# Edge-block steps of a graph network: K's bias on VectorE, the Q times K product on GpSimd, head sums one step later

### What does this kernel compute?

```python
def _L0_gnn_ref(x, edge_index, W_qkv, b_qkv, W_ff, b_ff):
    ...
    qkv = x @ W_qkv.T + b_qkv
    ...
    att = jnp.einsum('mhd,mhd->mh', Q[receivers], K[senders]) * INV_SQRT_DK
    seg_max = jax.ops.segment_max(att, receivers, num_segments=N)
    e = jnp.exp(att - jax.lax.stop_gradient(seg_max)[receivers])
    denom = jax.ops.segment_sum(e, receivers, num_segments=N)[receivers]
    attention = jnp.where(denom > 0, e / denom, jnp.zeros_like(e))
    out = jax.ops.segment_sum(attention[:, :, None] * V[senders], receivers, num_segments=N)
    return out.reshape(N, H * DV) @ W_ff.T + b_ff
...
x = _layernorm(x + _L0_gnn_ref(x, edge_index, ...))
# L1: messages embed_table[type][sender] * filter(edge), summed by receiver, concatenated with x, @ W_comb
x = _layernorm(x + _L1_gnn_ref(node_type_100, x, src, dst, ...))
```

### Which lines change?

TensorE no longer starts K's accumulation with a pass of a row of ones against the bias, once for each half of the block. VectorE adds the bias while it reads K from PSUM and writes a new tile, kr, as it already did for Q; with that the bank is free for the next block's transposes. GpSimd multiplies kr and qr one step later, right behind the node sum and ahead of the row gathers of that step, and VectorE reduces the product to head sums at the end of that later step, ahead of the next block's Q and K. The new tile takes room from a filler tile.

```diff
+        def products(b):                       # GpSimd
+            pool.wait_ge(e_q, b + 1)
+            pool.wait_ge(e_kr, b + 1)
+            after(pool, e_att, b)
+            pool.tensor_tensor(prod[:], flat(kr), flat(qr), ALU.mult).then_inc(e_prod, 1)
...
             if inside(g + 3):
                 z_add(g + 3)
             b = g - LEAD
+            if within(b - 1):
+                products(b - 1)
             if within(b) and within(b + 2):
                 receivers(b + 2)
                 senders(b + 2)
...
         def columns(n):                        # TensorE
             par = n % 2
             pe.wait_ge(e_g[par], 64 * (n // 2 + 1))
-            after(pe, e_prod, n)
+            after(pe, e_kr, n)
...
-                if bias:
-                    mm(to[:, t, :], ones_r[:], b_rows[:, o // D, :], start=True, stop=False)
                 for k in range(DC):
-                    mm(to[:, t, :], hi[:, k, e:e + P], w_hi[:, k, o:o + D], start=k == 0 and not bias, stop=False)
+                    mm(to[:, t, :], hi[:, k, e:e + P], w_hi[:, k, o:o + D], start=k == 0, stop=False)
...
+        def k_rows(b):                         # VectorE
+            dve.wait_ge(e_kp, b + 1)
+            after(dve, e_prod, b)
+            dve.tensor_tensor(kr[:], bank(A), b_raw[:, 1:2, :].to_broadcast([P, 2, D]), ALU.add).then_inc(e_kr, 1)
+
         def scores(b):
-            dve.wait_ge(e_kp, b + 1)
-            dve.wait_ge(e_q, b + 1)
-            dve.tensor_tensor(prod[:], ps[:, A, :], flat(qr), ALU.mult).then_inc(e_prod, 1)
             dve.wait_ge(e_prod, b + 1)
...
+            if within(b - 1):
+                scores(b - 1)
             if within(b):
                 q_rows(b)
-                scores(b)
+                k_rows(b)
```

More of the change, by code:

```diff
@@ L207, in build @@
     neg_a, neg_b, run_c, seg_c, ex_c, a_c = (sx(n, [RC, CH]) for n in ("neg_a", "neg_b", "run_c", "seg_c", "ex_c", "a_c"))
-    under_edges = sx("under_edges", [RC, 7 * D])
+    under_edges = sx("under_edges", [RC, 9 * D])
     same_c, next_c, first_c, last_c = (sx(n, [RC, CH]) for n in ("same_c", "next_c", "first_c", "last_c"))
@@ L240, in build @@
     prod = sb("prod", [P, 2 * D])
-    rest = sb("rest", [P, 15 * D])
+    kr = sb("kr", [P, 2, EB])
+    rest = sb("rest", [P, 13 * D])
     s_w = sem("weights_landed")
@@ L329, in build @@
     e_prod = sem("qk_ready")
+    e_kr = sem("k_rows_ready")
     e_att = sem("scores_ready")
@@ L901, in columns, with edge_product @@
             last.then_inc(e_xsp, 1)
-        def edge_product(to, hi, lo, o, bias):
+        def edge_product(to, hi, lo, o):
             for t in range(2):
                 e = t * P
-                if bias:
-                    mm(to[:, t, :], ones_r[:], b_rows[:, o // D, :], start=True, stop=False)
                 for k in range(DC):
-                    mm(to[:, t, :], hi[:, k, e:e + P], w_hi[:, k, o:o + D], start=k == 0 and not bias, stop=False)
+                    mm(to[:, t, :], hi[:, k, e:e + P], w_hi[:, k, o:o + D], start=k == 0, stop=False)
                     mm(to[:, t, :], hi[:, k, e:e + P], w_lo[:, k, o:o + D], start=False, stop=False)
@@ L918, in q_product @@
             after(pe, e_q, b)
-            edge_product(bank(C), xd_hi, xd_lo, 0, False).then_inc(e_qp, 1)
+            edge_product(bank(C), xd_hi, xd_lo, 0).then_inc(e_qp, 1)
         def k_product(b):
@@ L924, in k_product @@
             pe.wait_ge(e_xdc, b + 1)
-            edge_product(bank(A), xs_hi, xs_lo, D, True).then_inc(e_kp, 1)
+            edge_product(bank(A), xs_hi, xs_lo, D).then_inc(e_kp, 1)
         def v_product(b):
@@ L938, in score_chunks @@
             pe.wait_ge(e_att, B)
-            pe.wait_ge(e_prod, B)
+            pe.wait_ge(e_kr, B)
             pe.wait_ge(e_v, 2 * B)
```

### What did one profiled run look like?

One profiled execution on the slowest core, in us unless ns is written; L12 is line 12 of the kernel. 1 busy time (PEld: TensorE's weight loads), 2 busy tenths in 40 slices (PEclk: granted clock), 3 DMA queues, 4 the chain that ended last, 5 costly groups with the idle time before them and its releaser, 6 DMA issues.

```text
span 1078.7 us, 26159 instructions
## 1 busy us (share of the span) xinstructions
PE 1024.7 (95%) x7400; PEld 969.7 (90%) x7400; DVE 928.3 (86%) x2649; ACT 847.4 (79%) x2561; POOL 856.3 (79%) x760
## 2 busy tenths in 40 slices
PE   5889999999999999999999899979999999999993
PEld 4779999999999999999988788859999999999993
DVE  5878888898999898988899898748899999899992
ACT  3877777777776677777798999976888888888883
POOL 5588888888887787788599899746888888888884
PEclk9989999999999999999999999988999999999997
DMA  4876666776666666666566568565666666667641
GB/s 159 298 261 230 237 231 232 229 235 233 227 229 206 204 232 223 232 229 226 188 233 219 193 240 260 205 233 174 177 188 188 198 195 201 200 202 200 203 137 44
DMA packets 121392, 227.30 MB, mean 211 GB/s; under 512 B 33587, under 2 KB 61486, under 8 KB 121184
## 3 DMA queue, kind: packets, MB, share of 16 engines
q1 hardware_dynamic: 104000, 189.54, 52.5%
q0 software_dynamic: 17248, 36.08, 11.6%
HBM read 137.84 MB, written 93.59 MB: 215 GB/s over the span
## 4 chain that ended last, share of the span: by engine, by line
PE 77%; issue 6%; POOL 5%; DVE 4%; ACT 3%; SPq 2%; DMA 1%; DVEq 0%; ACTq 0%; POOLq 0%
PE ps L999 8%; PE ps L910 5%; PE ps L850 5%; PE ps L911 4%; PE ps L912 4%; PE ps L864 4%; PE ps L865 4%; PE ps L866 4%; PE ps L1038 4%; PE ps L871 3%; POOL zin L694 3%; PE ps L1009 2%; PE ps L979 2%; PE ps L1011 2%; PE ps L980 2%
## 5 line engine op out<-in xcount | busy, mean ns | idle before, releaser
L694 POOL TENSOR_TENSOR zin<-xin,bff_row 128x1024 f32<-128x1024 f32 x98 | 232.9, 2377 | 40.2 <-DMA xin<-in_x_dram 17.2
L1488 DVE SCALAR_TENSOR_TENSOR yn<-ps,r,bc 128x256 f32<-128x256 f32 x391 | 169.4, 475 | 51.8 <-PE ps L866 35.3
L871 PE MATMUL ps<-w_mix,zT 128*128 128x256 f32 x780 | 183.3, 386 | 10.3 <-ACT zT L1118 6.2
L871 PEld LDWEIGHTS ps<-w_mix,zT 128*128 128x128 f32 x780 | 145.1, 193 | 31.8 <-ACT zT L1118 8.6
L1133 ACT ACTIVATE junk<-yn 128x256 f32<-128x256 f32 x391 | 157.8, 415 | 5.2 <-DVE yn L1488 5.1
L1460 DVE BATCH_NORM_STATS2 stat<-zin 128x6 f32<-128x256 f32 x391 | 135.5, 409 | 7.4 <-POOL zin L694 5.8
L742 POOL DMA_INDIRECT xd<-in_x_dram,idx x98 | 95.2, 971 | 39.0 <-issue 19.0
L864 PE MATMUL ps<-mix_hi,z_hi 128*128 128x256 f32 x392 | 114.7, 292 | 3.0 <-DVE z_lo L1525 3.0
L748 POOL DMA_INDIRECT xs<-in_x_dram,idx x98 | 93.6, 955 | 29.6 <-issue 29.0
L772 POOL DMA_INDIRECT out_dram<-oe,idx x98 | 97.9, 999 | 24.1 <-issue 20.2
L736 POOL DMA_INDIRECT ty<-in_node_type_dram,src_i x98 | 96.1, 981 | 24.9 <-issue 24.0
(11 more groups left out here) (225 smaller groups left out, 3563.7 us busy)
## 6 DMA issues: line engine op xcount, KB each, us to landing
xin<-in_x_dram SPq DMA_DIRECT2D x97, 512.0 KB, 4.4
out_dram<-on SPq DMA_DIRECT2D x97, 512.0 KB, 2.9
xd_o<-xdT SPq DMA_DIRECT2D x49, 256.0 KB
v_o<-vT SPq DMA_DIRECT2D x49, 256.0 KB
v<-v_o SPq DMA_DIRECT2D x49, 256.0 KB, 2.6
xd<-xd_o SPq DMA_DIRECT2D x49, 256.0 KB, 3.8
abc<-a_o SPq DMA_DIRECT2D x196, 64.0 KB, 2.7
sbc<-same_o SPq DMA_DIRECT2D x49, 128.0 KB, 3.1
```

The lines of the kernel that those rows point to most:

```text
L694: pool.tensor_tensor(z, xx, bb, ALU.add).then_inc(n_z, 1)
L871: last = mm(ps[0:np_, half(g, j), (j % 2) * D:(j % 2 + 1) * D], zT[:, g % 2, k, j * P:j * P + np_], w_mix[:, k, :], start=k == 0, stop=k = ...
L1488: last = dve.scalar_tensor_tensor(out=yn[0:np_, q, j * D:(j + 1) * D], in0=ps[0:np_, half(g, j), (j % 2) * D:(j % 2 + 1) * D], scalar=r1[0 ...
```

### How long did it take before?

| | |
|---|---|
| median of 3 runs | 1075.42 us (1075.24 to 1076.83) |
| profiled execution | 1080.35 us, span 1078.7 us |
| TensorE matmul busy | 1024.7 us (95%), 7400 instructions |
| VectorE busy | 928.3 us (86%) |
| ScalarE busy | 847.4 us (79%) |
| GpSimd busy | 856.3 us (79%) |
| chain that ended last | TensorE 77%, issue 6%, GpSimd 5%, VectorE 4%, ScalarE 3% |

### Did it help?

New time over old: 1.0382, so slower.

The changed kernel takes 1117.74 us (1116.41 to 1118.08, 4 runs) against 1075.6 us for the kernel before: the ratio is 1.0382, 95% interval 1.0368 to 1.0395, or 41 us more (40 to 42). The profiled execution has a span of 1116.4 us.

What follows compares the result with a forecast made beforehand. GpSimd's stream was taken to bound the changed kernel at 10.27 us a step: 49 x (10.27 - 9.18) = 53 us more, less 8 to 12 for absorbed waits, about 43 us more, so 1119 us, likely 1098 to 1134.

Steps and rivals of the forecast that it cites:

- GpSimd's step would go from 8.99 to 10.27 us: Edge-block steps: GpSimd's stream, gaps before gathers included, takes 8.99 us; the new multiplication adds 1.28, making 10.27 a step.
- From 49 x (10.27 - 9.18) = 53 us, 8 to 12 would come off: Over 49 blocks, 53 us more, less 8 to 12 for waits absorbed around a clock dip and the phase's start.
- the 13.9 us of waits for TensorE: GpSimd's gathers wait for TensorE 13.9 us in all, cited in support of the waits that its stream absorbs.
- Once the lead is used up, every engine would run at GpSimd's pace: Edge-block steps: gathers feed the block two steps on, so GpSimd's multiplication can't be put off; 10.27 us a step.
- The two passes are worth 0.24 us a step, hidden behind GpSimd: Edge-block steps: without two rank-one passes TensorE alone needs 8.94 us instead of 9.18, below GpSimd's 10.27.
- The sum of 11.7 us: TensorE's saving from the two rank-one passes, over all 49 blocks: 11.7 us.
- The rival, 1064 us if the gaps are room: GpSimd's multiplication fills the 0.30 us gaps, about 1.6 us a step; TensorE's saving stands, 1064 us; faster given 9%.
- VectorE's work stays the same in sum: Edge-block steps: on VectorE an addition of the same shape replaces the multiplication of 0.69 us; busy 91.23 of 100 us.

### Why was the prediction right?

**The main cause is that GpSimd's stream was full, and the product made it longer.** In the edge-block steps its node sum, five or six indirect gathers and their gaps of 0.30 us need 8.99 us, where TensorE needed 9.18. The change put a product of 1296 ns between them. Over the 47 steps from the first edge-block step to the last one with row gathers, the stream took 436.9 us before and 483.2 us after, 9.30 and 10.28 a step. The node sums that open and follow these steps, before and then after:

```profile
72.11 2.38 POOL L694 TENSOR_TENSOR zin<-xin,bff_row 128x1024 f32<-128x1024 f32 x1
509.03 2.41 POOL L694 TENSOR_TENSOR zin<-xin,bff_row 128x1024 f32<-128x1024 f32 x1
...
71.80 2.39 POOL L696 TENSOR_TENSOR zin<-xin,bff_row 128x1024 f32<-128x1024 f32 x1
555.02 2.41 POOL L696 TENSOR_TENSOR zin<-xin,bff_row 128x1024 f32<-128x1024 f32 x1
```

A multiplication of 1289 ns at the same place that nothing reads or waits for, in the otherwise unchanged kernel, made it 35 us slower (1114.51 us); the change made it 41 us slower (1117.74). With the same change but the product on VectorE the kernel took 1077.09 us, where the kernel before took 1077.68 alongside.

- *GpSimd's step would go from 8.99 to 10.27 us.* Right: three steps in a row took 30.87 us, 10.29 each. The reading that made it so was to count the gaps ahead of the gathers as the gathers' own. They didn't fill: the gaps of 0.30 us were as long with the product in the stream.
- *From 49 x (10.27 - 9.18) = 53 us, 8 to 12 would come off, for waits that a clock dip leaves and for the start of the phase.* The total was right, 53 - 41 = 12 us, but its parts were not worked out, and that they came to this is partly luck. Those steps hold 46 products and not 49, as the first has none, and the last three products fall behind the last row gathers: 4 us less. The 46 added 46 x 1.29 = 59 us, the stream grew by 46.3, so 13 were absorbed. GpSimd's idle time in these steps fell by as much, from 83.6 to 70.4 us. Starting from 9.18 instead of 8.99 had already taken off 47 x 0.19 = 9 of these 13, so the waits absorb only 4 us beyond it, and the 13.9 us of waits for TensorE are in the main the same time counted again. The last 5 us are TensorE's lead, in the next point.
- *Once the lead is used up, every engine would run at GpSimd's pace.* Right in the steady steps. The lead and the end of the phase were given no size of their own. TensorE's last block started 11.5 us after GpSimd's stream of row gathers had ended before (520.5 and 509.03 us) and 6.3 us after it now (561.3 and 555.02), so the stream grew by 46 and the phase by 41. With the unread multiplication it was 1.2 us (556.1 and 554.86). The difference, 5.2 us, is a term that the prediction left out: the last block's transposes wait for the product, head sums, Q rows and K rows, one after the other. It makes up most of the 6 us between 35 and 41.
- *The two passes are worth 0.24 us a step, hidden behind GpSimd.* Right for the step: with 65 of GpSimd's 98 gathers of node types left out, all those of the edge-block steps, TensorE's step was 8.95 us with the change and 9.18 without (medians). Hidden: with the passes put back beside GpSimd's product the kernel took 1120.01 us, 1.0383 of the kernel before as timed alongside, against 1.0382 for the change. The sum of 11.7 us was too high. With those gathers left out, the kernel took 1065.8 us with the change and 1072.19 without it, some 7 us between them. Two of TensorE's steps in the second half of the phase, 9.39 and 9.96 us long without the change, took 10.97 and 10.79 with it, which takes back 2.4 us; what lengthened them stays open.
- *The rival, 1064 us if the gaps are room.* It fell, as the gaps stayed. That the changed kernel without those type gathers took nearly this, 1065.8 us, doesn't bear it out: 6 us of the way there come from leaving the gathers out, as the kernel before without them took 1072.19.
- *VectorE's work stays the same in sum.* Right: it was busy 83.04 us of 100, 8.5 us in a step of 10.29, after 91.23 of 100, 8.4 us in a step of 9.18, and two operations that read K out of PSUM, the old product and the new sum, take 692 and 680 ns.

The Trainium skill, "Perfetto Trace Analysis", Identifying the Most-Contended Engine, takes the engine with the highest occupancy for the bottleneck, and judges TensorE by other measures than its matmul time. Here the trace disagrees for GpSimd: in the steps that it sets, its occupancy is 85.70%, below TensorE's weight loads at 88.48%; it is found by having no waits for other engines.

### What carries over to other kernels?

Before work is moved to an engine, add up one period of its stream with the gaps that recur whatever its neighbours do, and hold that against the period of the engine that sets the pace; a busy share of 80% was 98% of the step here (8.99 of 9.18 us). An extra instruction that nobody reads, with the same operands in kind, tests such a move on its own: it costs a few lines and separates the instruction's length from the waits that a handover brings. If the room on the receiving engine is smaller than the instruction, take work off it first: here the same change gave 7 us when two thirds of the gathers of node types were left out.

### What was not expected of the hardware?

- A GpSimd multiplication of 128x512 elements took 1046 ns when both operands were the same 256-wide row, read twice, and 1289 to 1296 ns with two tiles of 512. One that is half as wide, 128x256, was tried with VectorE multiplying the other half. It took 0.71 to 0.76 us in the ten blocks in which VectorE's half did not run beside it, 0.97 to 1.01 us in 33 of the other 39, and 912 ns on average.
- With the product on VectorE, its multiplication, which reads both inputs from SBUF, stretched GpSimd's gather beside it: 1.40 instead of 0.95 us at 413.97 us, with VectorE's instruction at 413.85. So it was in 47 of the 49 blocks (1.23 to 1.47 us); in the other two the gather had begun first and took 0.97 us. Those 0.45 us account for 9.45 - 8.99 us of GpSimd's step in that kernel. In 12 blocks the multiplication began while GpSimd was at its node sum, and took 0.85 to 2.01 us itself instead of 0.68. The old multiplication, with one operand in PSUM, did nothing of the kind: in the same steps of the kernel before, all but three of some 250 gathers took 0.95 to 0.97 us. The Trainium skill, "SBUF — State Buffer", Who interferes with whom, has it that a VectorE instruction with two SBUF inputs contends with a GpSimd instruction that reads SBUF. These gathers and the two half products agree with that. The same section of the Trainium skill also reports that `tensor_tensor` did not stall DMAs issued from GpSimd; the 1.40 us gathers of this kernel, which were indirect ones, did grow, and the measurement decides. Which read or write of the gather was held up, no run here shows.
